# Combine stage of a soft-MoE layer: mean taken out of w2 and b2, sum and variance from one sum of squares, one pass for the result

## The diff under test

The mean over the 256 columns is subtracted from each row of w2 and from b2 before the experts use them, so that the expert rows, and every weighted sum of them, have mean zero. The extra column of the expert rows holds sqrt(256 x eps) in place of 1. ScalarE squares and sums a whole bank row of 258 columns, which gives 256 x (variance + eps x sum squared) of the unnormalised row; the root of a 256th of it divides the row, and the softmax sum cancels. VectorE then reads the bank, multiplies by the inverse root and adds x2 in one instruction. GpSimd has no work in the combine stage. w2 of expert 0 is summed on ScalarE and centred on GpSimd during the weights of batches 1 and 2; those of the later experts are summed and centred on VectorE during the expert before. The roundings of later weights move to later steps, eo's rounding is done in halves, the odd batches' combine weights are loaded into the room of snT, so that batch 1's load no longer waits for the experts' end, and the last batch is finished token tile by token tile.

```diff
-            comb_odd = sb("comb_odd", [P, E * N])
-            comb_in = [a[:, :].rearrange("p (e n) -> p e n", e=E) for a in (stage, comb_odd)]
+            comb_in = [stage[:].rearrange("p (e n) -> p e n", e=E),
+                       snT[:].bitcast(F32).rearrange("p a k n -> p (a k n)").rearrange("p (e n) -> p e n", e=E)]
...
-        ROUND_AT = [4, 6, 8, 10]
-        REST_AT = [5, 7, 9, 12]
+        ROUND_AT = [4, 6, 10, 12]
+        REST_AT = [5, 7, 12, 14]
+        SUM_AT, MEAN_AT, CENTRE_AT = (3, 4), 5, (6, 8)
...
-            load_combine(0, 0)
+            for u in range(2):
+                load_combine(u, u)
             experts_finished(sp)
-            load_combine(1, 1)
...
-            for c in range(2):
-                sp.wait_ge(end_ready, c + 1)
-                at = (B - 1) * NT + c * NT // 2
-                sp.dma_start(out_v[:, at:at + NT // 2, :], mix[:, 1, c * NT // 2:(c + 1) * NT // 2, :])\
-                    .then_inc(end_stored, 16)
+            for t in range(NT):
+                sp.wait_ge(end_ready, t + 1)
+                at = (B - 1) * NT + t
+                sp.dma_start(out_v[:, at:at + 1, :], mix[:, 1, t:t + 1, :]).then_inc(end_stored, 16)
...
+            def centre_out_rows(j):
+
+                pool.wait_ge(w2_summed, j + 1)
+                nc.gpsimd.tensor_scalar(w2_raw[:, j, :], w2_raw[:, j, :], w2_mean[:, j:j + 1], None, ALU.subtract)\
+                    .then_inc(w2_centred, 1)
...
-            rest_of_eo(pool, 1, 1, 1)
-            add_residual(0, 0)
-            with pool.Fori(1, PAIRS) as it:
-                for u in range(2):
-                    rest_of_eo(pool, 2 * it + u, u, 1)
-                    add_residual(2 * it + u - 1, 1 - u)
...
-            def combine(b, u):
+            def combine(b, u, last=False):
                 if not (isinstance(b, int) and b < 2):
-                    pe.wait_ge(mix_ready, b - 1)
+                    pe.wait_ge(out_ready, b - 1)
+                tail = 2 if last else 0
+                order = [(m, t) for m in range(E - tail) for t in range(NT)]
+                order += [(m, t) for t in range(NT) for m in range(E - tail, E)]
...
+            def sum_out_rows(j):
+
+                sc.wait_ge(w_loaded, 32)
+                act_fn(w2_row[:], w2_raw[:, j, :], ACT.Copy, scale=1.0 / D, accum_out=w2_mean[:, j:j + 1])\
+                    .then_inc(w2_summed, 1)
...
-            def keep_mix(b, u):
-
-                sc.wait_ge(z_inv, b + 1)
+            def square_mix(b, u, t):
+
+                sc.wait_ge(comb_used, (b + 1) * E)
+                act_fn(squared[:, t, :], bank[4 * u + t][:, 0:DZ], ACT.Square, bias=zero_col[:],
+                       accum_out=mix_sq[:, u, t:t + 1]).then_inc(mix_squared, 1)
+
+            def root_mix(b, u):
+                sc.wait_ge(mix_squared, (b + 1) * NT)
                 if not (isinstance(b, int) and b < 2):
-                    sc.wait_ge(out_stored[u], 16 * (b // 2))
-                for t in range(NT):
-                    last = act_fn(mix[:, u, t, :], bank[4 * u + t][:, 0:D], ACT.Copy, scale=rz_d[:, u, t:t + 1])
-                last.then_inc(mix_ready, 1)
+                    sc.wait_ge(out_ready, b - 1)
+                act_fn(rstd_d[:, u, :], mix_sq[:, u, :], ACT.Sqrt, bias=zero_col[:], scale=1.0 / D)                    .then_inc(mix_rooted, 1)
 
             def combine(b, u, first=False, last=False):
                 for m in range(BEGUN if first else 0, E):
-                    if m == 5 and not last:
-                        round_eo(b + 1, 1 - u)
                     round_combine(b, u, m, first)
-                    if m == 2 and not first:
-                        keep_mix(b - 1, 1 - u)
+                    if m == 1 and not first:
+                        round_eo(b, u, 1)
+                    if m == 4 and not first:
+                        square_mix(b - 1, 1 - u, 0)
+                        square_mix(b - 1, 1 - u, 1)
                     if m == 5 and not first:
+                        square_mix(b - 1, 1 - u, 2)
+                    if m == 6 and not first:
+                        square_mix(b - 1, 1 - u, 3)
                         root_mix(b - 1, 1 - u)
+                    if m == 7 and not last:
+                        round_eo(b + 1, 1 - u, 0)
...
             for t in range(NT):
-                last = act_fn(mix[:, 1, t, :], bank[4 + t][:, 0:D], ACT.Copy, scale=rz_d[:, 1, t:t + 1])
...
+                sc.wait_ge(end_mixed, t + 1)
+                act_fn(squared[:, t, :], bank[4 + t][:, 0:DZ], ACT.Square, bias=zero_col[:],
+                       accum_out=mix_sq[:, 1, t:t + 1]).then_inc(end_squared, 1)
+                sc.wait_ge(end_squared, t + 1)
+                act_fn(rstd_d[:, 1, t:t + 1], mix_sq[:, 1, t:t + 1], ACT.Sqrt, bias=zero_col[:], scale=1.0 / D)\
+                    .then_inc(end_rooted, 1)
...
+            def sum_rows(e, c):
+
+                dve.wait_ge(w_loaded, 32 * (e + 1))
+                cols = slice(c * KH // 2, (c + 1) * KH // 2)
+                v.tensor_reduce(w2_mean[:, cols], w2_raw[:, cols, :], AX.X, ALU.add).then_inc(w2_summed, 1)
...
+            def centre_rows(e, c):
+
+                dve.wait_ge(w2_summed, 3 * e + KH)
+                cols = slice(c * KH // 2, (c + 1) * KH // 2)
+                v.tensor_tensor(w2_raw[:, cols, :], w2_raw[:, cols, :], w2_mean[:, cols].unsqueeze(2)
+                                .to_broadcast([P, KH // 2, D]), ALU.subtract).then_inc(w2_centred, 1)
...
             def expert(e, q, first=False, last=False):
                 split_slots(e, 1, first)
                 for i in range(HALVES * KH):
                     rest_of_act(e, i)
+                    if not last:
+                        centre(e + 1, i, first)
...
-            def stats_of_mix(b, u):
-                dve.wait_ge(mix_ready, b + 1)
-                for t in range(NT):
-                    last = v.bn_stats(st_d[:, u, t, :], mix[:, u, t, :])
...
+            def mix_with_x2(b, u):
+
+                dve.wait_ge(mix_rooted, b + 1)
+                v.reciprocal(rstd_d[:, u, :], rstd_d[:, u, :]).then_inc(mix_inverted, 1)
...
                 for t in range(NT):
-                    last = v.bn_aggr(mv_d[:, u, t, :], st_d[:, u, t, :])
-                last.then_inc(m_aggr, 1)
...
+                    last = v.scalar_tensor_tensor(out=mix[:, u, t, :], in0=bank[4 * u + t][:, 0:D],
+                                                  scalar=rstd_d[:, u, t:t + 1], in1=x2_d[:, u, t, :],
+                                                  op0=ALU.mult, op1=ALU.add)
+                last.then_inc(out_ready, 1)
 
             def combine(b, u, first=False, last=False):
                 for m in range(BEGUN if first else 0, E):
                     rest_of_combine(b, u, m)
-                    if m == 0 and not first:
-                        invert_z(b - 1, 1 - u)
-                    if m == 4 and not first:
-                        stats_of_mix(b - 1, 1 - u)
-                    if m == 5 and not last:
-                        rest_of_eo(dve, b + 1, 1 - u, 0)
+                    if m in (0, 2) and not first:
+                        rest_of_eo(dve, b, u, m // 2)
                     if m == 7 and not first:
-                        norm_mix(b - 1, 1 - u)
+                        mix_with_x2(b - 1, 1 - u)
```

More of the change, by code:

```diff
@@ L64, in attention_then_soft_moe @@
         zero_col = sb("zero_col", [P, 1])
+        pad = sb("pad", [P, 2])
+        pad_r = sb("pad_r", [P, 2, 2], F32R)
+        w2_mean = sb("w2_mean", [P, KH])
+        b2_mean = sb("b2_mean", [P, E])
         gam = sb("gam", [P, KD])
@@ L151, in attention_then_soft_moe @@
             comb = sb("comb", [P, RING, N])
+            w2_row = sb("w2_row", [P, D])
         both.close()
@@ L177, in attention_then_soft_moe @@
             eo_r.append(sb("eo_r1", [P, 2, E, DZ], F32R))
-            comb_odd = sb("comb_odd", [P, E * N])
-            comb_in = [a[:, :].rearrange("p (e n) -> p e n", e=E) for a in (stage, comb_odd)]
+            comb_in = [stage[:].rearrange("p (e n) -> p e n", e=E),
+                       snT[:].bitcast(F32).rearrange("p a k n -> p (a k n)").rearrange("p (e n) -> p e n", e=E)]
             x2_d = sb("x2_d", [P, 2, NT, D])
             mix = sb("mix", [P, 2, NT, D])
-            rz_d = sb("rz_d", [P, 2, NT])
-            st_d = sb("st_d", [P, 2, NT, 6])
-            mv_d = sb("mv_d", [P, 2, NT, 2])
+            squared = sb("squared", [P, NT, DZ])
+            mix_sq = sb("mix_sq", [P, 2, NT])
             rstd_d = sb("rstd_d", [P, 2, NT])
@@ L300, in attention_then_soft_moe @@
         comb_used = sem("comb_used")
[L301 to L307, removed]
-        out_ready = sem("out_ready")
[L310 to L315, removed]
+        pad_set = sem("pad_set")
+        w2_summed = sem("w2_summed")
+        w2_centred = sem("w2_centred")
+        b2_summed = sem("b2_summed")
+        b2_centred = sem("b2_centred")
+        mix_squared = sem("mix_squared")
```

(184 more changed lines are left out.)

5 lines of the change are left out of this document (1 added, 4 removed).

## The computation

```python
combine = softmax(logits.reshape(b, n, e * s), axis=-1)
...
h  = gelu(einsum('besd,edh->besh', slots, w1) + b1)      # hidden 1024
eo = einsum('besh,ehd->besd', h, w2) + b2
out = einsum('bmd,bnm->bnd', eo.reshape(b, e * s, 256), combine)
x = x + layernorm(out)                                    # eps 1e-5, no gain, no bias
```

## Baseline

| | |
|---|---|
| time, median of 3 runs | 907.99 us (lowest 905.89) |
| span of the profiled execution | 906.5 us |
| busy: TensorE, VectorE, ScalarE, GpSimd | 95%, 69%, 55%, 14% |
| chain that ended last: PE, DVE, ACT, DMA | 86%, 9%, 2%, 2% |
| TensorE idle, 495 to 720 us (experts) | none: 75.00 of 75.00 us in each third |
| TensorE, VectorE busy, 845 to 858 us (combine) | 11.61 and 11.91 of 13.00 us |
| residual of 128x512 in the experts (L1615, VectorE) | 0.693 us |
| half of eo's residual (L367): VectorE, GpSimd | 1.22, 2.65 us |
| one token tile normalised (L1732, VectorE) | 0.409 us |
| root of two columns (L1216), a table load (L1188), ScalarE | 0.295, 1.283 us |

### Profiler output for the unedited kernel

The page is one execution under the profiler, slowest core; times in us unless marked ns, Lnnn a source line. Parts: engine busy times, 40 slices in busy tenths (PEclk is TensorE's granted clock), DMA queues, the critical chain, the costliest instruction groups (busy, mean ns, idle before and its releaser), DMA issues.

```text
span 906.5 us, 15936 instructions
## 1 busy us (share of the span) xinstructions
PE 860.1 (95%) x5336; PEld 761.2 (84%) x5336; DVE 629.0 (69%) x1368; ACT 499.3 (55%) x875; POOL 131.4 (14%) x107
## 2 busy tenths in 40 slices
PE   5999999878999999997999999999999999998895
PEld 4888888766888888886899999999999999998895
DVE  4888888668989899998454545453535453479997
ACT  5433333226767667776655555555555554566652
POOL 0011111114322333324000000000000000014422
PEclk9999999969999999999999999999999999999998
DMA  7011120004222222222320202020202020067652
GB/s 245 1 48 47 46 69 23 23 24 162 83 94 105 93 93 93 93 82 82 140 94 1 93 1 94 0 93 0 93 0 93 0 93 1 1 236 275 217 201 93
DMA packets 52231, 75.27 MB, mean 83 GB/s; under 512 B 3040, under 2 KB 33376, under 8 KB 52064
## 3 DMA queue, kind: packets, MB, share of 16 engines
q1 hardware_dynamic: 52192, 74.76, 23.9%
HBM read 49.59 MB, written 25.17 MB: 82 GB/s over the span
## 4 chain that ended last, share of the span: by engine, by line
PE 86%; DVE 9%; ACT 2%; DMA 2%; issue 1%; SPq 0%; DVEq 0%; ACTq 0%
PE bank L847 20%; PE bank L830 19%; PE bank L730 9%; PE bank L755 8%; PE bank L880 7%; DVE comb_r L1636 3%; PE bank L661 3%; PE bank L739 3%; PE bank L613 3%; PE bank L574 2%; PE bank L586 2%; PE bank L645 2%; PE bank L596 2%; PE bank L635 1%; PE bank L625 1%; DMA comb_odd<-combine_scratch 1%
## 5 line engine op out<-in xcount | busy, mean ns | idle before, releaser
L1615 DVE TENSOR_TENSOR act_r<-act,act_r 128x512 fp32r<-128x512 f32 x128 | 88.7, 693 | 188.5 <-ACT act_r L1138 188.5
L847 PEld LDWEIGHTS bank<-w_r,act_r 128*128 128x128 f32 x1536 | 200.8, 191 | 11.8 <-DVE act_r L1615 1.5
L847 PE MATMUL bank<-w_r,act_r 128*128 128x256 f32 x1536 | 204.0, 283 | 1.1 <-DVE act_r L1615 1.1
L830 PE MATMUL bank<-sl_r,w_r 128*128 128x512 f32 x768 | 199.7, 396 | 3.6 <-DVE sl_r L1595 3.6
L1133 ACT ACTIVATE act<-bank,b_sb 128x512 f32<-128x512 f32 x128 | 87.9, 687 | 152.8 <-PE bank L830 152.8
L830 PEld LDWEIGHTS bank<-sl_r,w_r 128*128 128x128 f32 x768 | 137.4, 191 | 26.9 <-issue 4.0
L755 PE MATMUL bank<-disp_r,y_r 128*128 128x512 f32 x384 | 103.6, 406 | 1.0 <-DVE disp_r L1523 0.9
L880 PE MATMUL bank<-eo_r,comb_r 128*128 128x258 f32 x768 | 96.3, 284 | 8.7 <-DVE comb_r L1636 8.7
L880 PEld LDWEIGHTS bank<-eo_r,comb_r 128*128 128x128 f32 x768 | 93.1, 189 | 11.8 <-DVE comb_r L1636 11.4
L730 PE MATMUL bank<-yT_r,snT 128*128 128x512 f32 x384 | 99.0, 393 | 1.2 <-DVE neg_lt L1490 1.2
L730 PEld LDWEIGHTS bank<-yT_r,snT 128*128 128x128 f32 x384 | 71.6, 188 | 16.9 <-issue 1.6
(11 more groups left out here) (143 smaller groups left out, 1184.2 us busy)
## 6 DMA issues: line engine op xcount, KB each, us to landing
stage<-in_w SPq DMA_DIRECT2D x16, 1024.0 KB, 6.7
combine_scratch<-comb SPq DMA_DIRECT2D x64, 256.0 KB, 2.0
stage<-combine_scratch SPq DMA_DIRECT2D x4, 2048.0 KB, 9.0
comb_odd<-combine_scratch SPq DMA_DIRECT2D x4, 2048.0 KB, 9.0
slots_eo<-in_x SPq DMA_DIRECT2D x8, 512.0 KB, 4.2
x_scratch<-stage SPq DMA_DIRECT2D x8, 512.0 KB, 3.0
x<-x_scratch SPq DMA_DIRECT2D x8, 512.0 KB, 3.9
x_d<-x_scratch SPq DMA_DIRECT2D x8, 512.0 KB, 6.8
```

Of the source, the lines that this page charges most:

```text
L830: last = pe.matmul(bank[i % RING][:, :], w1_r[q][:, a, k, j * P:(j + 1) * P], sl_r[f][:, c, k, :], start=(n == 0), stop=(n == len(steps) - 1))
L847: last = pe.matmul(bank[4 + 2 * f + c // 2][:, (c % 2) * D:(c % 2 + 1) * D], act_r[:, i % RING, a, c * S:(c + 1) * S], w2_r[q][:, w, j, :] ...
L1615: v.tensor_tensor(act_r[:, i % RING, 1, :], act[:, i % 2, :], act_r[:, i % RING, 0, :].bitcast(F32), ALU.subtract).then_inc(h_split, 1)
```

## On the chip

Change in run time: -1.7%.

The changed kernel takes 890.71 us (median of 4 runs, 890.26 to 894.48) against 907.99 us before (905.89 to 908.92, without one run of 1957.71 us); the ratio over all these runs is 0.9826, 95% interval 0.9809 to 0.9844, and that of the medians 0.981. It is faster by 1.7 to 1.9%. The profiled execution has a span of 889.0 us in place of 906.5.

The account below looks back on a forecast made before the run. VectorE, not TensorE, was taken to pace the combine stage from the second batch on. 907.99 - 8.7 (TensorE idle) - 4.2 (end) + 1 (centring) gave about 896 us; predicted 895.5, range 889 to 904.

Parts of the forecast that it names:

- the batches: Combine stage: nearly all of TensorE's 8.7 us of idle time should go.
- the end: After TensorE's last matmul: 6.36 us of exposed statistics shrink to about 2.2 us by token tile, gain 4.2 us.
- the centring: Experts: summing and centring w2 takes about 5 us of VectorE per expert; late first-expert weights add 1 us.
- What bounds the stage: Combine stage, from the second batch: VectorE sets the pace; TensorE waits 1.5 us a batch for residuals, slow beside GpSimd.
- The cost of the wait: Combine stage: a batch takes 13.45 us, its 96 matmuls need 11.95; the missing 1.5 us is TensorE waiting.
- The two other engines: Combine stage after the change: VectorE about 9.8 us and ScalarE about 9.3 us a batch, both below TensorE's 11.95.
- The way to 915 us: Slower case: Square and Sqrt evict each other's ScalarE table, 1.28 us each; centring delays each expert a microsecond or two.

## Looking back

### Why the prediction came out as it did

The main cause of the measured gain is that GpSimd no longer works beside VectorE in the combine stage. With the kernel before changed in that alone (eo's second half and the addition of x2 moved from GpSimd to VectorE) the time fell from 907.9 to 899.1 us, and with GpSimd's two passes put back into the changed kernel it rose from 890.7 to 909.7 us. That is about half of the gain of 17.3 us. The rest came with everything else in the change: the changed kernel with its last batch still finished as a whole took 893.3 us, and with the finish by token tile 890.7.

The forecast was 895.5 us with a range of 889 to 904; the measured 890.7 lies near its lower end. The sum's terms all missed the same way: the batches by 3.3 us, the end by 0.7, the centring by 1.0. No error made good another.

- **What bounds the stage.** The prediction said that from the second batch on TensorE waits for VectorE's residuals, and that the slow ones lie beside GpSimd's passes. This was right. The residual of 128x512 in the odd batches took 0.951 us on average before and 0.687 us after, and 0.683 us in the kernel before with GpSimd idle. With the mean and variance instructions left out and GpSimd kept, it stayed at 0.844 us and the kernel at 905.3 against 907.1 us.
- **What it does to a pair of instructions.** The timeline of the kernel before shows a batch's two GpSimd passes and the first slow residual:

```profile
855.75 2.73 POOL L541 TENSOR_TENSOR mix<-mix,x_d 128x1024 f32<-128x1024 f32 x1 [8.11 <-issue]
858.44 2.64 POOL L367 TENSOR_TENSOR eo_r<-slots_eo,eo_r 128x1024 fp32r<-128x1024 f32 x1
857.44 1.58 DVE L1636 TENSOR_TENSOR comb_r<-comb_odd,comb_r 128x512 fp32r<-128x512 f32 x1
```

  This residual ended at 859.02, 0.54 us after the first GpSimd pass (858.48). The next one began at 858.95, took 2.68 us and ended at 861.63, 0.55 us after the second pass (861.08). Both take 0.69 us when nothing holds them, and both ended at the same distance from GpSimd's end though they began 1.04 and 2.13 us ahead of it: they were held up, not slowed in proportion. With GpSimd put back into the changed kernel, a VectorE subtraction of 1.22 us that began 0.38 us after a GpSimd addition took 3.42 us and ended 1.1 us after the addition did. The hold goes both ways: GpSimd's half of eo's residual took 2.20 us where it began ahead of the VectorE residual (mean and variance left out), 2.64 where it began 0.58 us before such a residual ended (858.44 above), and 3.18 where it began 1.1 us before that subtraction ended. The Trainium skill, "SBUF — State Buffer", section "Who interferes with whom", says that a VectorE instruction with two inputs in SBUF and a GpSimd instruction that reads SBUF exclude each other, and that the later one waits for the earlier one's end. The trace agrees.
- **The cost of the wait: the term that was mis-sized.** The prediction took TensorE's 8.7 us of idle time as what the stage could gain, and 11.95 us (96 matmuls at 8.96 us for 72) as the least a batch can take. Its own 1.5 us a batch would have come to 10.5 us over the seven batches after the first. The stage gained 12.0 us, and a batch takes 11.56. The idle time between matmuls leaves out what each break costs besides: the same 768 matmuls were busy for 96.3 us with 14 waits and 92.5 us with one, (96.3 - 92.5) / 13 = 0.29 us a break. A stretch of 72 between two breaks therefore gives too slow a rate. The page of the profile before held the better number:

```profile
L880 PE MATMUL bank<-eo_r,comb_r 128*128 128x258 f32 x768 | 96.3, 284 | 8.7 <-DVE comb_r L1636 8.7
L880 PEld LDWEIGHTS bank<-eo_r,comb_r 128*128 128x128 f32 x768 | 93.1, 189 | 11.8 <-DVE comb_r L1636 11.4
```

  The weight loads of these matmuls idled 11.8 us there and 0.7 us after, while their busy time hardly moved (93.1 and 92.2 us). The Trainium skill, "Trainium Kernel Development and Optimization", section "Performance Expectations", says that matmul busy time judges badly how near a kernel is to its limit, since matmuls are pipelined, and that the weight loads' busy share and the share of peak arithmetic are the good measures. In this stage the trace agrees: without waits the loads fill 92.2 of 93.0 us. In the experts their idle time is no price of waits: the loads are busy 329.0 of 364.0 us while the matmuls, with up to 512 columns, idle 1.1 us.
- **The two other engines.** VectorE was forecast at 9.8 us and ScalarE at 9.3 us a batch. Two batches after show 9.2 and 8.8 us, both below TensorE's 11.56. That room is needed: with GpSimd idle, the old statistics kept and x2 added by VectorE, VectorE was busy 11.68 of 12.00 us, and the kernel took 899.1 us; with that one pass left out, 895.6 us.
- **The end.** Forecast 4.2 us, measured 4.9 (8.99 to 4.13 us from the last matmul to the end of the span). To the end of the last pass, which is what the prediction counted, it is 4.5 us (6.36 to 1.89); the last store, half the size, gave the other 0.4. With the last batch finished as a whole in the changed kernel the time was 893.3 us in place of 890.7, so the order by token tile, with its smaller stores, carries a little over half and the shorter chain the rest.
- **The centring of w2.** The 1 us added for the experts did not come: they took 363.96 us before and 364.00 after, with VectorE busy 36.3 us more (172.4 and 208.7 us). VectorE waited 3.0 us for the first expert's weights as foreseen, and no wait of TensorE followed: it idled 1.1 us in the experts before and after.
- **The way in which it would have been slower.** The way to 915 us was that Square and Sqrt evict each other's ScalarE table and that the centring holds up each expert. Neither happened: the stage has one table load of 1.283 us, as before, and the experts take the same time.

Put together: 12.0 for the batches, 4.9 for the end and 0.7 before the experts, less 0.04 in them, make the 17.5 us between the spans.

### What to carry to other kernels

Before work is given to GpSimd to relieve VectorE, look at the VectorE instructions that will run beside it: where both read their inputs from SBUF, as here, the offload of 2.4 us of VectorE work a batch cost more than it saved (907.9 us with it, 899.1 without), because the held-up instruction was the one TensorE waited for. Where weight loads fill a stage's time when nothing waits, as here (92.2 of 93.0 us), judge what a TensorE wait costs by the idle time of the weight loads rather than of the matmuls. VectorE or ScalarE work that is added to a stage in which TensorE is never idle can be free even when it takes another tenth of the stage, as long as it does not delay the next operand past its use.

### What the runs showed of the hardware

The hold between VectorE and GpSimd is long enough to undo a whole change: with the faster statistics and the shorter end kept, two GpSimd passes a batch cost 19 us (909.7 against 890.7 us), more than the 17.3 us that the change had gained. How much they cost depends on which VectorE instruction stands behind them: in the old order the residuals of the second and third tile waited, in the new one half of eo's residual as well.

The profile counts the time in which VectorE is held as busy. A batch before showed VectorE busy for 12.35 of 13.43 us; with GpSimd idle, x2 not added and half of eo's residual more for VectorE to do, it was busy for 10.61 of 11.50 us. A high busy share beside GpSimd's work is therefore no proof of too much work.

Not every VectorE instruction is held, and two inputs in SBUF are not needed for it. Ahead of the experts in the kernel before, a GpSimd subtraction runs from 422.13 to 424.54 us. A VectorE subtraction of 128x512 with one input in PSUM, begun at 422.55, took 0.68 us beside it, as it does on average (0.674 us). A VectorE copy of 128x1024 from SBUF to SBUF, begun at 423.15, took 1.94 us where it mostly takes 0.69, and ended 0.55 us after GpSimd's end.

A ScalarE square with a sum is two records in the trace, 0.462 us for the 128x258 square and 0.194 us for the read of the sum; the squares of two tiles nevertheless start 0.45 us apart, so the read overlaps the squares.
